# Four-block chain of grouped convolutions and mixtures: 32-row matmul tiles everywhere, and x halved by one long operation per engine

## What was changed

All matmuls of the convolutions and mixtures now use tiles of 32 rows. For a convolution, row group g of TensorE holds group g of the channels, and works for itself into a bank of its own: six shifts of x are whole (32 rows, 128 columns: the four output phases at once), six more are packed in pairs into three by tiles of 32x32. The program interleaves the four row groups one matmul at a time, each three steps behind the one before. x is no longer moved by DMA; instead the mixing matrices are turned to other partitions in chunks of four batch elements. x is halved into a buffer laid out phase by phase by one operation of 128x2048 on ScalarE and then one on VectorE. In ScalarE's program this operation stands between the read of the mix0 banks and the read of the conv0 banks, and in VectorE's too.

```diff
-MOVES = 2 * G
-HALF_ROWS = P // 2
-PAIRS = ((0, 2), (1, 3))
-ORDER = (0, 2, 1, 3)
-TERMS = 4
-HALF_COLUMNS = 16
+SHIFTS = K + PH - 1
+WHOLE = range(PH - 1, K)
+PACKED = 3
+SKEW = 3
+CHUNK = 4
+WAIT = 2
+PIECES = G * (PH - 1)
+JR = 8
+J = P // JR
 
 
...
         x_in = [sb(f"x_in{s}", [P, L]) for s in range(XB)]
-        x_half = [sb(f"x_half{s}", [P, PH, 2, N], F16) for s in range(2)]
-        conv0_in = [sb(f"conv0_in{s}", [P, G, 2, N + 2], F16) for s in range(2)]
-        mix0_in = sb("mix0_in", [P, PH, 2, N], F16)
-        conv1_in = sb("conv1_in", [P, G, 2, N + 2], F16)
-        mix1_in = sb("mix1_in", [P, PH, 2, N], F16)
-        by_tap = mix1_in[:].rearrange("p q h n -> p (q h n)").bitcast(BF16)
-        toep_abs = [by_tap[:, G * REACH * P * l:G * REACH * P * (l + 1)].rearrange("p (g m c) -> p g m c", g=G, m=REACH)
-                    for l in range(2)]
-        experts_abs = [by_tap[:, 2 * G * REACH * P:], sb("experts_abs1", [P, NE * P], BF16)[:]]
+        x_half = [sb(f"x_half{s}", [P, 2, PH, N + 2], F16) for s in range(2)]
+        mix_in = [sb(f"mix{l}_in", [P, G, 2, N], F16) for l in range(2)]
+        conv1_in = sb("conv1_in", [P, 2, PH, N + 2], F16)
...
-            def move_x(b):
-                s = b % 2
-                if b >= 2:
-                    sp.wait_ge(product[0], PH * (b - 1))
-                for ph in range(2):
-                    sp.wait_ge(x_split, PH * b + 2 * ph + 2)
-                    for g in range(G):
-                        sp.dma_start(conv0_in[s][64 * ph:64 * (ph + 1), g, :, 1:N + 1],
-                                     x_half[s][CG * g:CG * (g + 1), 2 * ph:2 * ph + 2]).then_inc(x_moved[s], 16)
 
...
+            def turn(l, chunk, piece):
+
+                g, q = divmod(piece, PH - 1)
+                q += q >= g
+                first = CHUNK * chunk
+                sp.dma_start(turned[l][CG * q:CG * (q + 1), chunk % 2, :, g],
+                             mats[l][CG * g:CG * (g + 1), first:first + CHUNK]).then_inc(turned_loaded[l][chunk % 2], 16)
+
...
             for i in range(TURNS):
                 if i + XB < NB:
                     load_x(i + XB)
-                if i + 1 < NB:
-                    move_x(i + 1)
+                chunk, at = i // CHUNK + 1, i % CHUNK
+                if at >= WAIT and chunk < NB // CHUNK:
+                    if chunk >= 2:
+                        sp.wait_ge(product[1], PH * CHUNK * (chunk - 1))
+                        sp.wait_ge(product[3], PH * CHUNK * (chunk - 1))
+                    each = PIECES // (CHUNK - WAIT)
+                    for l in range(2):
+                        for piece in range(each * (at - WAIT), each * (at - WAIT + 1)):
+                            turn(l, chunk, piece)
                 if 0 <= i - 2 < NB:
                     store(i - 2)
...
-            def high_x(b, q):
+            def high_x(b):
                 s = b % 2
-                if q == 0:
-                    act.wait_ge(x_scale_ready, b + 1)
-                    if b >= 2:
-                        act.wait_ge(x_moved[s], 16 * MOVES * (b // 2))
-                nc.scalar.activation(x_half[s][:, q, HI, :], x_in[b % XB][:].rearrange("c (n p) -> c p n", p=PH)[:, q, :],
-                                     ACT.Copy, scale=scale[:, b:b + 1]).then_inc(x_high, 1)
+                act.wait_ge(x_scale_ready, b + 1)
+                if b >= 2:
+                    act.wait_ge(product[0], G * (b - 1))
+                nc.scalar.activation(x_half[s][:, HI, :, 1:N + 1], x_in[b % XB][:].rearrange("c (n p) -> c p n", p=PH), ACT.Copy, scale=scale[:, b:b + 1]
+                                     ).then_inc(x_high, 1)
+
...
                 m0, c0, m1, c1 = steps_of(i)
                 if m0 is not None:
-                    for h in range(G):
-                        evacuate(1, m0, h, conv1_in[:, h, HI, 1:N + 1], MIX[h])
+                    for q in range(PH):
+                        evacuate(1, m0, q, conv1_in[:, HI, q, 1:N + 1], MIX[q])
+                if i + 1 < NB:
+                    high_x(i + 1)
                 if c0 is not None:
-                    for place, q in enumerate(ORDER):
-                        evacuate(0, c0, place, mix0_in[:, q, HI, :], CONV[q])
-                if i == 1:
-                    for jj in range(2):
-                        high_mats(1, jj)
+                    for g in range(G):
+                        evacuate(0, c0, g, mix_in[0][:, g, HI, :], CONV[g])
+                if i == 0:
+                    high_taps(1)
+                    high_terms(1)
+                    high_mats(1)
                 if m1 is not None:
                     if m1 == 0:
                         act.wait_ge(bias3_ready, 1)
-                    for place in range(PH):
-                        output(m1, place)
-                for place, q in enumerate(ORDER):
-                    if c1 is not None:
-                        evacuate(2, c1, place, mix1_in[:, q, HI, :], CONV[q])
-                    if i + 2 < NB:
-                        high_x(i + 2, place)
+                    for q in range(PH):
+                        output(m1, q)
+                if c1 is not None:
+                    for g in range(G):
+                        evacuate(2, c1, g, mix_in[1][:, g, HI, :], CONV[g])
 
...
-            def low_x(b, q):
-                s = b % 2
-                dve.wait_ge(x_high, PH * b + q + 1)
-                nc.vector.scalar_tensor_tensor(x_half[s][:, q, LO, :],
-                                               x_in[b % XB][:].rearrange("c (n p) -> c p n", p=PH)[:, q, :],
-                                               scale[:, b:b + 1], x_half[s][:, q, HI, :], ALU.mult, ALU.subtract
-                                               ).then_inc(x_split, 1)
+            def low_x(b):
+                dve.wait_ge(x_high, b + 1)
+                half = x_half[b % 2][:, :, :, 1:N + 1]
+                nc.vector.scalar_tensor_tensor(half[:, LO], x_in[b % XB][:].rearrange("c (n p) -> c p n", p=PH), scale[:, b:b + 1], half[:, HI],
+                                               ALU.mult, ALU.subtract).then_inc(x_split, 1)
 
...
                 m0, c0, m1, c1 = steps_of(i)
                 if m0 is not None:
-                    for h in range(G):
-                        lower(1, m0, h, lambda half: conv1_in[:, h, half, 1:N + 1], MIX[h])
-                        if h == 0:
+                    for q in range(PH):
+                        lower(1, m0, q, lambda half: conv1_in[:, half, q, 1:N + 1], MIX[q])
+                        if q == 0:
                             pad(m0)
-                for place, q in enumerate(ORDER):
-                    if c0 is not None:
-                        lower(0, c0, place, lambda half: mix0_in[:, q, half, :], CONV[q])
-                    if i + 1 < NB:
-                        low_x(i + 1, place)
-                if i == 1:
-                    for jj in range(2):
-                        split_mats(1, jj)
+                if i + 1 < NB:
+                    low_x(i + 1)
+                if c0 is not None:
+                    for g in range(G):
+                        lower(0, c0, g, lambda half: mix_in[0][:, g, half, :], CONV[g])
...
+                    bias_after_mix1()
+                    split_mats(1)
                 if i + 2 < NB:
                     scale_x(i + 2)
                 if i + 3 < NB:
                     largest_x(i + 3)
                 if c1 is not None:
-                    for place, q in enumerate(ORDER):
-                        lower(2, c1, place, lambda half: mix1_in[:, q, half, :], CONV[q])
+                    for g in range(G):
+                        lower(2, c1, g, lambda half: mix_in[1][:, g, half, :], CONV[g])
 
...
+            def mix(l, b, q):
+
+                rows = slice(CG * q, CG * (q + 1))
+                chunk = b // CHUNK
+                pe.wait_ge(split[2 * l], G * (b + 1))
+                if b % CHUNK == 0:
+                    pe.wait_ge(turned_loaded[l][chunk % 2], 16 * PIECES * (chunk // 2 + 1))
+                if l == 0 and b >= 2:
+                    pe.wait_ge(y_ready, PH * (b - 2) + q + 1)
+                if l == 1 and b + 1 < NB:
+                    pe.wait_ge(split[1], PH * (b + 1) + q + 1)
+                if l == 1 and b + 1 == NB:
+                    pe.wait_ge(y_ready, PH * (b - 1) + q + 1)
+                for g in range(G):
+                    by = mats[l][rows, b] if g == q else turned[l][rows, chunk % 2, b % CHUNK, g]
+                    for n, (w, x) in enumerate(PASSES):
+                        first, final = g == 0 and n == 0, g == G - 1 and n == len(PASSES) - 1
+                        last = nc.tensor.matmul(MIX[q][:], by[:, w, :], mix_in[l][rows, g, x, :], start=first, stop=final,
+                                                tile_position=(CG * q, 0))
+                        if final:
+                            last.then_inc(product[2 * l + 1], 1)
+                        yield
+
```

(168 more changed lines are left out.)

512 lines of the change are left out of this document (204 added, 308 removed).

## The program it belongs to

```python
# x: (32, 128, 2048) float32, c = cond_128: (32, 128)
def conv_block(x, c, weight, c_weight, bias):        # L0 and L2
    out = conv1d(x, weight, kernel=9, pad=4, groups=4)   # 128 -> 128 channels, 32 per group
    return out + (c @ c_weight.T)[:, :, None] + bias[None, :, None]

def mix_block(x, c, W0, b0, W1, b1, W2, b2, weight, bias_k):   # L1 and L3
    h = gelu(gelu(c @ W0 + b0) @ W1 + b1)
    att = softmax(h @ W2 + b2)                       # (32, 8)
    agg_w = einsum("bk,koi->boi", att, weight)       # one 128x128 matrix per batch element
    return einsum("boi,bih->boh", agg_w, x) + (att @ bias_k)[:, :, None]

x = x + conv_block(x, ...L0); x = x + mix_block(x, ...L1)
x = x + conv_block(x, ...L2); x = x + mix_block(x, ...L3)
```

## The kernel as it stood

| | |
|---|---|
| median of 3 runs | 709.9 us |
| the profiled execution | 709.1 us, span 707.2 us |
| PE busy | 642.4 us (91%) |
| ACT busy | 552.4 us (78%) |
| DVE busy | 544.8 us (77%) |
| mean granted clock of TensorE | 0.986 of full |
| bank read by ACT, 128x512 (L309, mix_in) | 599 ns |
| bank read by DVE, 128x512 (L412, mix_in) | 688 ns |
| mixture matmuls, 48 of them (timeline, L667) | 2.77 us |
| steady turns: one every | 18.5 and 19.0 us (L400 at 304.17, 322.70 and 341.73 us) |

### Profiler output for the unedited kernel

The page is one execution under the profiler, slowest core; times in us unless marked ns, Lnnn a source line. Parts: engine busy times, 40 slices in busy tenths (PEclk is TensorE's granted clock), DMA queues, the critical chain, the costliest instruction groups (busy, mean ns, idle before and its releaser), DMA issues.

```text
span 707.2 us, 27842 instructions
## 1 busy us (share of the span) xinstructions
PE 642.4 (91%) x12676; PEld 308.5 (44%) x12676; DVE 544.8 (77%) x845; ACT 552.4 (78%) x673; POOL 18.0 (3%) x66
## 2 busy tenths in 40 slices
PE   3346578999999999999999999999999999999996
PEld 2116233444444444444454444444444444444442
DVE  5862764898888888888887888888888888787841
ACT  3433435888888888988998888888888888999676
POOL 0000000000000000000000000000000000000000
PEclk9999977999999999999999999999999999999999
DMA  8566332456465565566666555555555666444412
GB/s 344 173 98 108 81 95 68 127 164 170 139 182 163 175 175 165 171 180 182 181 176 178 131 164 163 158 169 166 173 171 165 178 181 181 121 121 121 122 62 120
DMA packets 48773, 108.92 MB, mean 154 GB/s; under 512 B 5520, under 2 KB 38544, under 8 KB 40464
## 3 DMA queue, kind: packets, MB, share of 16 engines
q1 hardware_dynamic: 48656, 107.14, 53.7%
HBM read 37.92 MB, written 33.55 MB: 101 GB/s over the span
## 4 chain that ended last, share of the span: by engine, by line
PE 55%; DVE 21%; ACT 12%; DMA 7%; SPq 3%; issue 1%; ACTq 0%; DVEq 0%
PE bank L612 31%; DVE x_half L405 9%; PE bank L627 8%; PE bank L682 8%; ACT x_half L296 7%; DMA conv_in<-x_half 6%; PE bank L667 5%; DVE mix_in L412 4%; DVE conv_in L412 3%; SPq L237 3%; ACT mix_in L309 2%; ACT y_out L316 1%; DVE mats L467 1%; PE bank L730 1%; DMA x_in<-in_x 1%
## 5 line engine op out<-in xcount | busy, mean ns | idle before, releaser
L612 PE MATMUL bank<-conv_in,toep_half 128*32 128x512 f16 x6144 | 363.9, 385 | 11.6 <-DMA conv_in<-x_half 7.9
L612 PEld LDWEIGHTS bank<-conv_in,toep_half 128*32 128x32 f16 x6144 | 163.7, 97 | 197.0 <-issue 36.0
L412 DVE SCALAR_TENSOR_TENSOR mix_in<-bank,mix_in 128x512 f16<-128x512 f32 x256 | 174.1, 688 | 85.1 <-ACT mix_in L309 84.9
L309 ACT ACTIVATE mix_in<-bank 128x512 f16<-128x512 f32 x256 | 149.7, 599 | 103.6 <-PE bank L612 59.6
L296 ACT ACTIVATE x_half<-x_in,scale 128x512 f16<-128x512 f32 x128 | 175.9, 1382 | 5.0 <-DVE scale L400 4.1
L405 DVE SCALAR_TENSOR_TENSOR x_half<-x_in,scale,x_half 128x512 f16<-128x512 f32 x128 | 179.2, 1401 | 0.1
L316 ACT ACTIVATE y_out<-bank,bias,y_scale 128x512 f32<-128x512 f32 x128 | 167.5, 1542 | 1.7
L412 DVE SCALAR_TENSOR_TENSOR conv_in<-bank,conv_in 128x512 f16<-128x512 f32 x128 | 82.4, 686 | 35.0 <-ACT conv_in L309 35.0
L627 PE MATMUL bank<-conv_in,toep_half 64*32 64x512 f16 x3072 | 95.5, 378 | 0.0
L667 PE MATMUL bank<-mix_in,mats 128*32 128x512 f16 x1536 | 88.5, 379 | 3.2 <-DVE mix_in L412 3.2
L682 PE MATMUL bank<-mix_in,mats 128*32 128x512 f16 x1536 | 89.0, 379 | 0.0
(11 more groups left out here) (122 smaller groups left out, 130.6 us busy)
## 6 DMA issues: line engine op xcount, KB each, us to landing
x_in<-in_x SPq DMA_DIRECT2D x32, 1024.0 KB, 8.7
conv_in<-x_half SPq DMA_DIRECT2D x256, 128.0 KB, 3.6
out<-y_out SPq DMA_DIRECT2D x32, 1024.0 KB, 5.7
toep<-in_toep SPq DMA_DIRECT2D x2, 768.0 KB, 8.3
experts<-in_experts SPq DMA_DIRECT2D x2, 512.0 KB, 10.7
expert_rows<-in_expert_rows SPq DMA_DIRECT2D x2, 512.0 KB, 11.3
y_out<-rows_high SPq DMA_DIRECT2D x16, 64.0 KB
y_out<-rows_low SPq DMA_DIRECT2D x16, 64.0 KB
```

Of the source, the lines that this page charges most:

```text
L309: nc.scalar.activation(dst, bank[:], ACT.Copy, scale=DOWN).then_inc(high[k], 1)
L412: nc.vector.scalar_tensor_tensor(half(LO), bank[:], DOWN, half(HI), ALU.mult, ALU.subtract).then_inc(split[k], 1)
L612: last = nc.tensor.matmul(CONV[q][CG * g:CG * (g + 1), :], toep_half[l][:, w, g, m, CG * q:CG * (q + 1)], of[:, g, x, m:m + N], start=star ...
```

## Forecast, written ahead of the run

The chain through both long operations, with some low clock, was taken to bound each turn at 21.7 us: about 2.8 us more in 30 turns, 84 us, less some 15 us of set-up, makes 778 us, range 735 to 830.

## Measured

Slower: a run takes 18.6% more time than it did.

The kernel takes 843.0 us after the change (838.25 to 851.51, 4 runs) against 710.0 us before: ratio 1.186, 95% interval 1.178 to 1.194. The prediction said slower, 778 us, with 735 to 830 as range; the time lies above the range.

A forecast was written before the change was run, and what follows sets the result against it.

The forecast's parts named there:

- four row groups run side by side: TensorE in a steady turn: four 32-row groups at once, some 0.22 us per step of four, 78 steps in 17.3 us.
- the chain of the long operations: Steady turn: mix0 4.6, its read 0.7, high half 4.5, low half 4.4, conv0 read 0.8, conv1 6.0; 21.0 us.
- weights can follow fast enough: TensorE's weight loads: 64 loads and matmuls of 32x128 in 0.69 us were taken to show that loading keeps up.
- the low clock: TensorE after an idle pause in part of the turns: up to 2 us added, taking the turn from 21.0 to 21.7.
- a shorter set-up gives back some 15 us: Set-up before the turns: conv0 begun earlier and no expert rows moved, some 15 us less.

## Review

### Why the prediction was wrong: the direction held, three terms of the sum did not

**Main cause.** The change took some 130 us (843.0 us is the median of the four executions, 839.8 us the profiled one, from which the differences here are taken). 89 us of them lie in the steady turns, where two things that hardly cost before now limit the turn together, and neither shows fully while the other stands. One is the long operation per engine, which puts the high half (4.14 us) and the low half (3.90 us) of x one behind the other and ahead of the bank reads that conv1 waits for. The other is that TensorE runs out of instructions in the packed steps of sixteen 32x32 tiles. (A step is one matmul in each of the four row groups; a packed step has four small ones in each.) The four kernels that have one, both or neither:

| | packed steps of 16 tiles | packed steps of 8 tiles (half the taps wrong or zero) |
|---|---|---|
| x by one long operation per engine | 839.8 us, turns 22.36 | 786.7 us, turns 20.54 |
| x in four pieces, same place | 793.3 us, turns about 21.0 | 718.5 us, turns 18.34 |

Cutting the long operations alone gives 46 us, the fewer instructions alone 53 us, and both give 121 us, 22 us more than the sum, because each fills the time that the other leaves. Beside these, the new loop order of the writes of the mixing matrices costs 30 us, nearly all in the set-up: with that order turned round the kernel took 810.1 us. If they add up, the three are worth 151 us, more than the 130 lost, so the rest of the change, fewer steps and no DMAs for x, would be a gain of some 20 us behind them. That is an estimate: the kernel with all three mended was not run.

**Right: four row groups run side by side.** The prediction took 27 steps for a convolution and 12 for a mixture, 17.3 us for a turn's 78. Where nothing stops them, 36 whole-tile matmuls take 2.13 us (timeline, at 378.51 us), nine steps of four with the last one's end. In the timeline such steps of four 32x128 tiles, each with its own weights, start 0.21 to 0.22 us apart.

**Right: the chain of the long operations.** The prediction put a turn at 21.0 us along the chain of mix0, its read, the high half, the low half, the first conv0 read and conv1. In a turn that the chain ruled the pieces were 4.20, 3.89 and 0.61 us and then conv1. With the pauses nearly gone and the long operations left as they are, turns are 20.54 us. The pieces were a little over-sized, 4.5 and 4.4 us for 4.14 and 3.90. That a later place in the program is no remedy was learnt only from the run that moved both long operations behind the conv0 reads: 889.0 us. The serial 8 us then stand ahead of the conv1 reads and hold up the next conv0.

**Wrong: "weights can follow fast enough".** So the sum had nothing for the supply of TensorE, and it costs 2.4 us of pauses in each turn. The prediction read the words from 64 loads and matmuls of 32x128 in 0.69 us, some 93 matmuls in a microsecond. That showed the rate of a short burst and not how long it can be held. A turn has 528 matmuls, each with a load, where it had 384, and they come 144 at a time in the packed steps. The timeline after (start us, us, engine line op, count, idle before):

```profile
400.26 1.13 PE L650 MATMUL bank<-conv_in,taps_half 32*32 32x512 f16 x47 [1.88 <-issue]
...
401.33 3.49 PE L639 MATMUL bank<-conv_in,taps_half 32*128 32x512 f16 x36
...
408.94 0.59 PE L623 MATMUL bank<-mix_in,turned 32*128 32x512 f16 x5 [1.74 <-issue]
...
411.40 1.48 PE L650 MATMUL bank<-x_half,taps_half 32*32 32x512 f16 x85
...
413.16 1.09 PE L650 MATMUL bank<-x_half,taps_half 32*32 32x512 f16 x59 [0.28 <-issue]
```

From the first pause to the second there are 126 matmuls with as many loads, from the second to the third 128, so these pauses lie some 256 instructions apart. The trace's DMA packets say why: instructions come in blocks of 16384 bytes, and each of the 99 pauses of over 0.3 us between 300 and 600 us, in the kernel after the change and all its variations that had any, ends 1.1 to 1.7 us after such a block has landed; the wait for VectorE ends anywhere from 0.5 to 7.7 us after one. No two blocks start closer than 3.3 us there, while a packed step of 32 instructions takes 0.239 us and eight of them, one block, 1.9 us. The pauses shrink from 31.6 us in 300 us to 7.0 when the packed steps issue 8 tiles instead of 16, with as many steps (a block then lasts 3.7 us), and vanish when all tiles are whole (6.9 us). So they go with the density of instructions and not with the number of steps. The Trainium skill, "Runtime: NRT & Kernel Launch", section "Instruction fetch mechanics", says that an engine's instructions come in blocks of 256 by a DMA of its own and that this is mostly hidden behind the issue. The packets and the distance between the pauses agree with the block, and the instruction queue moved 136 packets where it moved 100 before; that the fetch is hidden does not hold here, with 2.4 us of pauses in a turn. Why the blocks come no closer than 3.3 us, when a packet itself takes about 1.1 us, stays open.

**Right in size: the low clock.** The prediction allowed 0.7 us a turn for it. The same nine steps that take 2.13 us took 3.49 us behind a pause of 1.88 us, at a granted clock of 0.64 to 0.68. But there are few such stretches: the clock is at its lower level, 1.2 instead of 2.4 GHz, for 30.7 of the 581 us from turn 2 to turn 28, a mean of 0.97, and half the speed for 30.7 us costs at most 15.4 us, or 0.6 us a turn. It fell behind waits of either kind: at 400.7 us behind the pause that ended at 400.26, and at 308.6 us behind a wait of 2.38 us for VectorE that ended at 307.94. With whole tiles and no pauses it was 1.00 from 150 to 700 us, and waits of at most 0.9 us did not lower it.

**Luck in the turn.** The turn was put at 21.7 us and is 22.36, and it is so near for a reason that the prediction did not have. It expected TensorE to idle nearly 4 us a turn ahead of conv1; there it waits 0.8 us (11.0 us in 300), and 2.4 us go to the pauses. The long operations with few pauses make turns of 20.54 us, 1.2 us below the forecast, and the pauses, which it put at nothing, bring 1.8 us on top. The steps at full clock (17.2 us), the waits and pauses (3.2) and the low clock (0.6) make 21.0 us; the other 1.3 us lie in steps in which only some of the row groups could go on and in the ends of matmuls ahead of each wait, and were not told apart.

**Wrong: "a shorter set-up gives back some 15 us".** This is the largest single miss, 34 us: turn 2 came 18.8 us later, not earlier. The cause is in the code: the 32 reads that write the mixing matrices now have the batch element innermost, so each float16 lands 512 bytes behind the last. They took 2.65 us on ScalarE and 2.75 us on VectorE where they took 0.60 and 0.68 us before. With the 16 outputs innermost they took 598 ns again on ScalarE, and turn 2 started at 124.6 us, 9.6 us earlier than before the change. So the shorter set-up was there, and was hidden by a loop order that the prediction had not priced.

**Not priced: the ends.** The last stretch, from turn 28 on, is 22.9 us longer, of which four turns at the steady difference of 3.4 us account for 14. In the last turns the four row groups, issued in one stream, wait one behind the other for their banks: the four starts of the last mix1 but one lie at 806.0, 808.3, 810.7 and 813.6 us, each behind a read by ScalarE and one by VectorE, and from 810.3 to 817.1 us the granted clock is 0.50, where it is 1.00 from 626 to 700 us before the change.

**The sum.** Predicted +84 us from 30 turns and -15 us from the set-up. Measured by the trace: +89 us in 26 intervals, +19 us up to turn 2 and +23 us behind turn 28. At the predicted 2.8 us a turn, 26 turns are 73 us and four are 11. So of the 62 us between 778 and 839.8, 34 come from the set-up, 16 from the steady turns and 12 from the ends.

### What to carry to other kernels

Cutting a long operation in four costs little (5.0 us for 4.14 on ScalarE, 4.7 for 3.90 on VectorE) and lets the second engine start behind the first quarter; one long operation on each of two engines that depend on each other is serial time, and moving it behind the next reads only changed who waited. Before tiles are packed more densely, count the instructions that a turn feeds to TensorE and how many come in one burst: 288 loads and matmuls in 2.15 us was more than it was given here, at best a block of 256 every 3.3 us. Look at the innermost step of every write, in the set-up too: 32 writes with a step of 512 bytes cost 30 us.

### What the runs showed of the hardware

- TensorE's instructions came in DMA packets of 16384 bytes, 0.9 to 2.0 us each and never closer than 3.3 us from start to start (300 to 600 us of all eight traces). In packed steps TensorE ran out of them and paused, for up to 4.7 us, until 1.1 to 1.7 us after the next packet had landed; with 384 matmuls in a turn instead of 528, the same steps ran with 7.0 us of pauses in 300 us instead of 31.6, and with whole tiles with none.
- A write of float16 with a step of 512 bytes took 2.65 us for 128x512 on ScalarE and 2.75 us on VectorE, against 0.60 us with 16 contiguous values. A read of float32 with a step of four elements took 4.14 us for 128x2048 on ScalarE and 3.90 us on VectorE, where VectorE's x_max, another operation, reads as many contiguous elements in 2.27 us. The Trainium skill, "SBUF — State Buffer", section "Door 1: The DMA port swizzle (why `[64,N]` ≈ `[32,N]`)", has a note that accesses within one 16-byte line run at full rate and each new line costs extra. Both rows agree in kind, and the write costs far more than the read, 5.2 ns for each value (2652 / 512) against 2.0 (4142 / 2048).
- A packed step of sixteen 32x32 tiles took 0.239 us (144 matmuls in 2.15 us) and one of eight 32x64 tiles 0.232 us (72 matmuls from 411.11 to 413.20 us), where a step of four 32x128 tiles took 0.2145 us.
